# Edge groups of a graph-network kernel: padding to tiles of 128 edges, and groups of two blocks put last

## The diff under test

Each block's list is padded to a multiple of 128 edges, so the worst case is 806 groups of 256. A group can then hold a tile of one block and a tile of the next. Such groups are put at the end: an order of the groups is computed on VectorE and TensorE, and the last 50 groups (`mixed`) handle two blocks, with two matmuls for the features, two sums (the second in `ps_e`) and two additions to `acc`; they all use the bank `ps_x` for features. SyncE reads the order and copies each group's indices and places from SBUF to SBUF, in place of GpSimd's copy. The sort runs its last step too, since the order of edges within 256 now matters. Groups 750 to 805 are written out. Declarations, and lines that only pass on arguments, are cut.

```diff
...
 GROUPS = -(-(E + BLOCKS * (GROUP - 1)) // GROUP)
-RUN = (E + BLOCKS * (GROUP - 1)) // GROUP
+RUN = -(-((E + BLOCKS * (P - 1)) // P) // TILES)
+MIXED = RUN - BLOCKS - 1
...
 PAD_ROW = -(-REST // P)
-LOOPS = (RUN - SLOTS) // SLOTS
+LOOPS = (MIXED - 3) // SLOTS
...
 +    run_place = key[0]
+    past, order = (sdst[:, k * GROUPS:(k + 1) * GROUPS].bitcast(F32) for k in range(2))
...
     ps_blk = [ps_x_flat[:, 0:GROUPS // 2], ps_e[:, 0:GROUPS // 2]]
+    ps_next = ps_x_flat[:, GROUPS // 2:GROUPS // 2 + RUN - MIXED]
+    ps_sums = [ps_s, ps_e[:, 0:VCOLS]]
...
     ENDS = ((0, BLOCKS * 2 // 3), (BLOCKS * 2 // 3, BLOCKS))
-    LAST_STEP = TILES.bit_length() - 1
+    LAST_STEP = 0
...
         return isinstance(g, int)
+    def mixed(g):
+        return fixed(g) and g >= MIXED
+    def feat_bank(g, u):
+        return ps_f[0 if mixed(g) else u % 2]
+    def added(g):
+        return 2 * (g + 1) - MIXED if mixed(g) else g + 1
...
 +        def indices(g, u):
+            at = sp.value_load(order_row[0:1, bass.ds(g, 1)], min_val=0, max_val=GROUPS - 1)
+            if not (fixed(g) and g < SLOTS):
+                sp.wait_ge(s_x, g - SLOTS + 1)
+            sp.dma_start(idx[:, u, :], sdst[:, bass.ds(at * TILES, TILES)]).then_inc(s_idx[u], 16)
+            sp.dma_start(run_place[:, bass.ds(g * TILES, TILES)],
+                         splace[:, bass.ds(at * TILES, TILES)]).then_inc(s_idx[u], 16)
+            return at
+        sp.wait_ge(s_blkrow, 1)
+        sp.wait_ge(s_sdst, 1)
+        sp.wait_ge(s_splace, 1)
+        first_at = [indices(g, g % SLOTS) for g in HEAD]
...
         sp.wait_ge(s_nout, 48)
-        sp.wait_ge(s_blkrow, 1)
         sp.wait_ge(s_pout, 16)
-        def load(g, u):
+        def load(g, u, at):
...
             sp.dma_start(place_bc[:, u, :],
-                         place_flat[bass.ds(g * GROUP, GROUP)].rearrange("(o n) -> o n", o=1)
+                         place_flat[bass.ds(at * GROUP, GROUP)].rearrange("(o n) -> o n", o=1)
                          .to_broadcast([P, GROUP])).then_inc(s_in[u], 16)
+            if mixed(g):
+                n = g - MIXED
+                blk_b = sp.value_load(blk_next[0:1, n:n + 1], min_val=0, max_val=BLOCKS)
+                sp.dma_start(hblk_b[:, u, :], hsrc_d[bass.ds(blk_b * P, P), :]).then_inc(s_inb[u], 16)
         for g in HEAD:
-            load(g, g % SLOTS)
+            load(g, g % SLOTS, first_at[g])
...
             for u in range(SLOTS):
-                load(index(i, u), u)
+                at = indices(index(i, u), u)
+                load(index(i, u), u, at)
         for g in TAIL:
-            load(g, g % SLOTS)
+            at = indices(g, g % SLOTS)
+            load(g, g % SLOTS, at)
...
         pool.partition_all_reduce(w_all[:, :], w_abs[:, :], P, RMAX).then_inc(s_wmaxa, 1)
-        pool.wait_ge(s_sdst, 1)
         pool.wait_ge(s_nout, 48)
-        def stage_index(g, i, u):
-            if not (fixed(g) and g < SLOTS):
-                pool.wait_ge(s_rows[u], i * 32)
-            pool.tensor_copy(idx[:, u, :], sdst[:, bass.ds(g * TILES, TILES)]).then_inc(s_idx, 1)
-        def gather(g, u):
+        def gather(g, i, u):
...
                 pool.wait_ge(s_wgt, g - (SLOTS - 1))
-            pool.wait_ge(s_idx, g + 1)
+            pool.wait_ge(s_idx[u], (i + 1) * 32)
...
             if not (fixed(g) and g + SLOTS - 1 >= RUN):
-                gather(g + SLOTS - 1, (u - 1) % SLOTS)
-            if not (fixed(g) and g + SLOTS >= RUN):
-                stage_index(g + SLOTS, i + 1, u)
+                gather(g + SLOTS - 1, i + (u + SLOTS - 1) // SLOTS, (u - 1) % SLOTS)
...
         for g in range(SLOTS - 1):
-            stage_index(g, 0, g)
-            gather(g, g)
-        stage_index(SLOTS - 1, 0, SLOTS - 1)
+            gather(g, 0, g)
...
         dve.wait_ge(s_total, 1)
-        link(dve.tensor_scalar(grp_i[:, :], ps_s_bank[:, 0:BUCKETS], float(GROUP - 1), None, ALU.add))
-        link(dve.tensor_scalar(grp_i[:, :], grp_i[:, :], GROUP.bit_length() - 1, None, ALU.logical_shift_right))
+        link(dve.tensor_scalar(grp_i[:, :], ps_s_bank[:, 0:BUCKETS], float(P - 1), None, ALU.add))
+        link(dve.tensor_scalar(grp_i[:, :], grp_i[:, :], P.bit_length() - 1, None, ALU.logical_shift_right))
...
         dve.tensor_scalar(pad_act[:, :], iota_row[:, :], sigma[:, 0:1], None, ALU.mult)
-        link(dve.scalar_tensor_tensor(need[:, :], groups[:, BLOCKS:BUCKETS], float(GROUP),
+        link(dve.scalar_tensor_tensor(need[:, :], groups[:, BLOCKS:BUCKETS], float(P),
...
         link(dve.tensor_tensor_scan(ends[:, :], ones[:, 0:BLOCKS], groups[:, 0:BLOCKS], 0.0, ALU.mult, ALU.add))
-        link(dve.tensor_tensor(ends[:, :], ends[:, :], ident[:, 0:BLOCKS], ALU.mult))
-        link(dve.tensor_reduce(end_col[:, :], ends[:, :], AX.X, ALU.add))
-        dve.tensor_scalar(iota_group[:, :], iota_group[:, :], end_col[:, 0:1], None, ALU.is_ge).then_inc(s_past, 1)
+        link(dve.tensor_copy(ends_i[:, :], ends[:, :]))
+        link(dve.tensor_scalar(ends_i[:, :], ends_i[:, :], 1, None, ALU.bitwise_and))
+        link(dve.tensor_copy(odd[:, :], ends_i[:, :]))
+        link(dve.scalar_tensor_tensor(valid[:, :], groups[:, 0:BLOCKS], 0.0, odd[:, :], ALU.is_gt, ALU.mult))
+        dve.tensor_copy(marks[:, 0, :], ends[:, :])
+        dve.tensor_tensor(twice[:, :], ends[:, :], odd[:, :], ALU.subtract)
+        dve.tensor_scalar(away[:, :], valid[:, :], -2.0 * T, 2.0 * T + 1, ALU.mult, ALU.add)
+        link(dve.tensor_tensor_scan(rank[:, :], ones[:, 0:BLOCKS], valid[:, :], 0.0, ALU.mult, ALU.add))
+        every = rank[:, BLOCKS - 1:BLOCKS]
+        link(dve.scalar_tensor_tensor(marks[:, 1, :], twice[:, :], 0.5, rank[:, :], ALU.mult, ALU.subtract))
+        link(dve.tensor_tensor(marks[:, 1, :], marks[:, 1, :], away[:, :], ALU.add))
+        link(dve.tensor_scalar(marks[:, 2, :], rank[:, :], every, float(RUN - 1), ALU.subtract, ALU.add))
+        link(dve.tensor_tensor(marks[:, 2, :], marks[:, 2, :], valid[:, :], ALU.mult))
+        link(dve.tensor_scalar(marks[:, 3, :], twice[:, :], 0.5, every, ALU.mult, ALU.subtract))
+        link(dve.tensor_tensor(marks[:, :, :], marks[:, :, :],
+                               ident[:, 0:BLOCKS].unsqueeze(1).to_broadcast([P, 4, BLOCKS]), ALU.mult))
+        link(dve.tensor_reduce(mark[:, :], marks[:, :, :], AX.X, ALU.add))
+        dve.tensor_scalar(extra[:, :], iota_group[:, MIXED:RUN], -1.0, mark[:, 3:4], ALU.mult, ALU.add)
+        link(dve.tensor_scalar(past, iota_group[:, :], mark[:, 1:2], None, ALU.is_ge))
+        link(dve.scalar_tensor_tensor(extra[:, :], iota_group[:, MIXED:RUN], mark[:, 2:3], extra[:, :],
+                                      ALU.is_equal, ALU.mult))
+        dve.tensor_tensor(past[:, MIXED:RUN], past[:, MIXED:RUN], extra[:, :], ALU.add).then_inc(s_past, 1)
...
             turn += 1
+            halves = [slice(half * (GROUPS // 2), (half + 1) * (GROUPS // 2)) for half in range(2)]
...
                 dve.wait_ge(s_blkp, 1)
-                for half in range(2):
-                    last = dve.tensor_copy(blk_row[:, half * GROUPS // 2:(half + 1) * GROUPS // 2], ps_blk[half])
+                for half, mine in enumerate(halves):
+                    last = dve.tensor_tensor(order[:, mine], ps_blk[half], iota_group[:, mine], ALU.add)
+                link(last)
+                dve.tensor_copy(order_row[:, :], order)
+                link(dve.tensor_scalar(extra[:, :], order[:, MIXED:RUN], 2.0, 1.0, ALU.mult, ALU.add))
+                dve.tensor_scalar(past_b[:, :], extra[:, :], mark[:, 0:1], None, ALU.is_ge)
+                dve.tensor_scalar(past, order, 2.0, mark[:, 0:1], ALU.mult, ALU.is_ge).then_inc(s_past, 1)
+            elif t == 2:
+                dve.wait_ge(s_blkp, 2)
+                dve.tensor_copy(blk_next[:, :], ps_next)
+                for half, mine in enumerate(halves):
+                    last = dve.tensor_copy(blk_row[:, mine], ps_blk[half])
...
                               ALU.bitwise_and).then_inc(s_sdst, 1)
-            link(dve.tensor_scalar(splace_i[:, a:z], key_i[1 - k][:, a:z], PLACE_BIT, 255,
+            link(dve.tensor_scalar(key_i[k][:, a:z], key_i[1 - k][:, a:z], PLACE_BIT, 255,
                                    ALU.logical_shift_right, ALU.bitwise_and))
-            dve.tensor_copy(splace[:, a:z], splace_i[:, a:z]).then_inc(s_splace, 1)
+            dve.tensor_copy(splace[:, a:z], key_i[k][:, a:z]).then_inc(s_splace, 1)
...
             dve.wait_ge(s_in[u], (i + 1) * 32)
+            if mixed(g):
+                dve.wait_ge(s_inb[u], (i - (MIXED - u + SLOTS - 1) // SLOTS + 1) * 16)
...
                                      ALU.max, ALU.subtract).then_inc(s_hid, 1)
-        def add_up(g, blk):
+        def blocks_of(g):
+            blks = [dve.value_load(blk_row[0:1, bass.ds(g, 1)], min_val=0, max_val=BLOCKS)]
+            if mixed(g):
+                n = g - MIXED
+                blks.append(dve.value_load(blk_next[0:1, n:n + 1], min_val=0, max_val=BLOCKS))
```

(119 more changed lines are left out.)

## What the kernel has to compute

```python
h = maximum(layernorm(x), 0)
e = concatenate([h[src], h[dst]], axis=-1)                  # E x 128
g1 = lrelu(einsum('ef,hgf->heg', e, gate_w1))               # 4 x E x 64
alpha = lrelu(einsum('heg,hog->heo', g1, gate_w2))          # 4 x E x 1
a = node_vec[dst][None, :, None] * exp(alpha)
rowsum = segment_sum(a, src)                                # 4 x N x 1
m1 = lrelu(einsum('ef,hgf->heg', e, msg_w1))                # 4 x E x 128
beta = lrelu(einsum('heg,hog->heo', m1, msg_w2))            # 4 x E x 64
out = x + mean over heads of segment_sum(a / rowsum[src] * beta, src)
```

## Baseline

| | before |
|---|---|
| median of 3 runs | 4062.99 us |
| lowest and highest run | 4062.77 and 4063.01 us |
| profiled execution's own time | 4063.09 us |
| its span in the profile | 4061.3 us |
| TensorE matmuls busy | 3678.8 us, 91% |
| VectorE busy | 3823.0 us, 94% |
| ScalarE busy | 3537.8 us, 87% |
| GpSimd busy | 3016.5 us, 74% |
| chain of work that ended last | TensorE 90%, VectorE 7%, ScalarE 2% |
| mean granted TensorE clock | 0.959 of full speed |

### Profiler output for the unedited kernel

How to read it: one execution, slowest core, us unless ns; L and a number is a source line. 1 busy time by engine, 2 the same in 40 slices (tenths; PEclk the granted TensorE clock), 3 DMA queues, 4 the chain that set the end, 5 groups by cost and what they waited for, 6 DMA issues and landing times.

```text
span 4061.3 us, 165448 instructions
## 1 busy us (share of the span) xinstructions
PE 3678.8 (91%) x52605; PEld 3379.6 (83%) x52605; DVE 3823.0 (94%) x8135; ACT 3537.8 (87%) x7957; POOL 3016.5 (74%) x3336
## 2 busy tenths in 40 slices
PE   1211999999999999999999999999999999999996
PEld 0211899999999999999999999999999999999995
DVE  8999899999999999999999999999999999999998
ACT  8432899999999999999999999999999999999996
POOL 0000788888888888888888888888888888888884
PEclk9555999999999999999999999999999999999998
DMA  1030222222222222222222222222222222222232
GB/s 38 0 30 9 47 38 38 39 37 38 38 38 38 37 38 38 38 38 38 39 38 38 38 38 38 37 38 38 38 38 37 39 38 38 38 38 39 38 38 30
DMA packets 323696, 147.04 MB, mean 36 GB/s; under 512 B 187338, under 2 KB 296851, under 8 KB 323667
## 3 DMA queue, kind: packets, MB, share of 16 engines
q0 software_dynamic: 53120, 55.35, 11.8%
q1 hardware_dynamic: 270226, 91.36, 10.5%
q10 hardware_dynamic: 320, 0.00, 0.0%
HBM read 140.59 MB, written 5.33 MB: 36 GB/s over the span
## 4 chain that ended last, share of the span: by engine, by line
PE 90%; DVE 7%; ACT 2%; issue 0%; DMA 0%; SPq 0%; POOL 0%; POOLq 0%; DVEq 0%; ACTq 0%
PE ps_b L1144 14%; PE ps_a L1125 13%; PE ps_a L1126 13%; PE ps_a L1127 13%; PE ps_s L1171 7%; PE ps_b L1133 5%; PE ps_s L1172 5%; PE ps_b L1135 5%; PE ps_b L1134 5%; PE ps_b L1152 4%; DVE key L699 3%; DVE key L700 3%; PE ps_e L1112 1%; PE ps_x L1112 1%; PE ps_e L1114 1%; PE ps_x L1114 1%
## 5 line engine op out<-in xcount | busy, mean ns | idle before, releaser
L436 POOL DMA_INDIRECT rows<-node_d,idx x1660 | 1631.4, 983 | 402.8 <-issue 395.0
L927 DVE SCALAR_TENSOR_TENSOR hid_lo<-ps_a,hid_hi 128x512 f16<-128x512 f32 x2490 | 1634.8, 685 | 151.9 <-ACT hid_hi L560 151.9
L560 ACT ACTIVATE hid_hi<-ps_a 128x512 f16<-128x512 f32 x2490 | 1396.9, 595 | 252.7 <-PE ps_a L1127 231.3
L1125 PE MATMUL ps_a<-feat,w_src 128*128 128x256 f16 x4980 | 1358.6, 273 | 0.9 <-DVE hid_lo L927 0.4
L1126 PE MATMUL ps_a<-feat,w_dst 128*128 128x256 f16 x4980 | 1358.6, 273 | 0.0
L1127 PE MATMUL ps_a<-feat,w_lo 128*128 128x256 f16 x4980 | 1358.5, 273 | 0.0
L443 POOL TENSOR_TENSOR vals<-beta,vals 128x512 f32<-128x512 f32 x830 | 956.3, 1152 | 204.3 <-DVE vals L945 117.0
L427 POOL COPY idx<-sdst 128x2 int32 (+1 forms) x830 | 424.9, 512 | 357.0 <-DVE sdst L910 352.7
L1135 PE MATMUL ps_b<-w_hi,hid_lo 128*128 128x64 f16 x6640 | 666.8, 193 | 0.0
L1134 PE MATMUL ps_b<-w_lo,hid_hi 128*128 128x64 f16 x6640 | 666.1, 193 | 0.0
L1133 PE MATMUL ps_b<-w_hi,hid_hi 128*128 128x64 f16 x6640 | 665.5, 192 | 0.0
(11 more groups left out here) (198 smaller groups left out, 7868.8 us busy)
## 6 DMA issues: line engine op xcount, KB each, us to landing
place_bc<-place_d SPq DMA_DIRECT2D x830, 64.0 KB
rows<-node_d,idx POOLq DMA_INDIRECT x1660
hblk<-hsrc_d SPq DMA_DIRECT2D x830, 32.0 KB
node_d<-node SPq DMA_DIRECT2D x1, 1625.0 KB, 21.0
hsrc_d<-node SPq DMA_DIRECT2D x2, 800.0 KB, 20.8
out_dram<-xc SPq DMA_DIRECT2D x1, 1024.0 KB
splace<-in_src_dram SPq DMA_DIRECT2D x1, 768.0 KB
sdst<-in_dst_dram SPq DMA_DIRECT2D x1, 768.0 KB
```

The source lines that it names most:

```text
L436: pool.indirect_dma_start(out=rows[:, u, t, :], out_offset=None, in_=node_d, in_offset=bass.IndirectOffsetOnAxis(ap=idx[:, u, t:t + 1], ax ...
L560: act.activation(hid_hi[:, s, c, :, :], ps_a[c][:, :, :], ACT.Relu).then_inc(s_hids, 1)
L927: dve.scalar_tensor_tensor(hid_lo[:, s, c, :, :].rearrange("p a g -> p (a g)"), ps_a_flat[c], 0.0, hid_hi[:, s, c, :, :].rearrange("p a g ...
L1125: pe.matmul(o, w1_src[:, 2 * c + k, :], feat[:, f, 0, :], start=True, stop=False)
```

## Expected

The prediction took TensorE's matmuls to bound ordinary groups at 4.34 us each, and VectorE the two-block groups and the start. 4063 - 104 + 12 + 11 = 3982 us, range 3970 to 4006 us.

## On the chip

The kernel now needs 1.8% less time.

The changed kernel takes 3989.02 us (median of 4 runs, 3988.54 to 3989.24) where the kernel before takes 4063.0 us beside it. The ratio is 0.9818, with a 95% interval of 0.9801 to 0.9835: the time falls by 74 us, or 1.8%, clear of the scatter of the runs.

The account below looks back on a forecast made before the run.

Parts of the forecast that it names:

- groups of two blocks: Last 50 groups: a second VectorE add makes VectorE set the pace, 0.13 to 0.35 us a group, 7 to 18 us, taken as 12.
- 24 groups fewer: Group loop: padding gives 806 groups where 830 ran, each worth 4.34 us of TensorE's time, so 104 us removed.
- start of the groups: Ahead of the groups, VectorE is the path: merge step, order operations and DMA issues together add 11 us.
- one more merge step: Sort ahead of the groups: 1664 columns as two VectorE operations of 832 columns, about 1.1 us each.
- the operations that make the order: Ahead of the groups: some four wide operations and some fifteen small ones add about 6 us.
- SyncE's issues: Ahead of the store of the places: twelve small DMA issues of 0.33 us add about 2 to 4 us.
- SyncE's queue: Every group: two transfers added to a queue issuing 0.67 us in each 4.34 us, counted as no cost.
- the added transfers and GpSimd's relief: Every group: index copies leave GpSimd, where nothing waited, and two transfers join another queue; neither is counted.
- The feared way to a slower kernel: 56 written-out groups: code fetch or SyncE's longer list stalls each over 1.5 us, giving 4066 us; chance of slower 0.04.

## Review

### Why the prediction held, and where two of its terms were off

The main cause of the 74 us is that 24 groups of 256 edges are gone. The program always runs its fixed worst case of groups, however many the edges fill, and that falls from 830 to 806. The kernel before with nothing but the count set to 806 took 3959.5 us where it took 4063.45, and 104.0 us / 24 is 4.33 us a group, which fits the 4.337 us from one group to the next (the cadence) in the traces before and after. The prediction had this term as 24 x 4.34 = 104 us, and it was right.

The prediction then added 23 us for what the change gives back: 12 for the groups of two blocks and 11 for the start. The runs and traces show 30 us. The fall is 1.8%, and the forecast's 3982 us would have been 2.0%; whoever asks for 2% before calling a kernel faster would call this one the same, to which the prediction gave a chance of 0.01.

| term | predicted | measured |
|---|---|---|
| 24 groups fewer | -104 | -104.0 |
| groups of two blocks | +12 | +19.4 |
| start of the groups | +11 | +10.5 |
| time | 3982 | 3989.0 |

**The groups of two blocks** were said to be paced by VectorE at 0.13 to 0.35 us above the 4.34 us, because of the second add (the upper end is 0.34 us by its own figures, 4.47 + 0.21 - 4.34). VectorE does set the pace, and from group 756 to 800 the cadence is 4.67 us, 0.33 us above. This is the term that was mis-sized: the middle of the range was taken, and what fills the range was named wrongly. With the second read of a block number into a register taken away, both adds kept, the cadence at first was 4.43 us. So the second add by itself costs 0.09 us a group, since VectorE had 0.2 us of idle time a group to pay it with, and the second read costs 0.24 us on top. VectorE is then busy 99% of the time, or 4.39 us a group, near to the 4.47 us that the prediction worked out for VectorE without any wait; with the read it is busy 95%. The prediction did not count the read at all. A read does not show as busy time, and the profile lists it as VectorE's queue: 0.30 us to fetch, 0.19 us of register work, and in the trace 0.62 to 0.64 us from the start of the first read to that of the second. Nothing behind them in the queue was issued meanwhile. The Trainium skill says in "PSUM — Partial Sum Buffer", section "Engine vs sequencer instructions", that VectorE's queue is strictly first in, first out and that sequencer-only instructions, such as those on semaphores, are a class of their own, executed on the sequencer. The trace agrees as to the order: in one such group the register work of the second read ends at 3828.32 us, and the next compare, which stands behind it, starts at 3828.89 us. The Trainium skill's "DMA: Bandwidth & Descriptors", section "Latency and other measured facts", gives a floor of about 600 ns for such a load; the record here is 300 ns by itself, and only with the register work behind it does it come near to that.

The other part of that term is the end: the last five gaps between adds sum to 21.4 us where they are 17.1 us with all groups handled as ordinary ones, 4.3 us more. The prediction had no such end. Treating all 50 as ordinary saved 19.4 us; by the adds in the two traces that is 14.9 for the 44 gaps from group 756 to 800, 0.6 ahead of them and 4.3 at the end, less 0.8 by which the first add came later in that run.

**The start** was taken as some 2 us for one more merge step (its operations put at 1.1 us each, where their own extrapolation gives 1.02 and the trace shows 0.94 to 1.03), 6 us for the operations that make the order, and 2 to 4 us for SyncE's issues. Its sum, 11 us, stands against 10.5 us at the first add (436.7 and 447.3 us; traces of kernels with the same start differ by up to 1.7 us there), but by luck, as errors both ways cancelled. The sort ends 4.2 us later and not 8 (407.67 against 403.45 us). The twelve copies of indices and places for the first six groups hold SyncE's queue from 407.75 to 419.25 us, 11.5 us and not 2 to 4, and the store of the places behind them, from which each group's load needs its share, starts 11.6 us after the sort where it started 1.8 us after it: the prediction counted the 0.33 us of an issue and left out the reads of registers, the computed addresses and that these copies take 0.50 to 0.54 us to issue. VectorE's first compare therefore came 14.1 us later (426.0 against 411.9 us), and of that 3.6 us were regained by the first add, because the gathers on GpSimd were done by then and its first multiply waited only for VectorE. With the store of the places put ahead of the copies the first compare came 9.6 us sooner and the time did not fall (3990.8 us): GpSimd's gathers, whose indices then came late, ended that stretch.

**SyncE's queue** was said to have room, with 0.67 us of issues in each 4.34 us. That step failed, though it cost little here. In an ordinary group after the change the queue waits 10.6 us in 100 us, or 0.46 us a group, and so needs 3.9 us of 4.34. In a group of two blocks it needs 4.88 us on the mean, does not wait at all, and falls behind from group to group: its copy of a group's indices is issued 49.6 us ahead of the group's add at group 756 and 39.8 us ahead at group 800, where with all groups ordinary it is 48.8 us. While VectorE takes 4.67 us the lead lasts. With VectorE relieved of its second read the time was 3982.5 us, with its second add gone too 3982.6 us, and only without SyncE's read and load for the second block as well did it reach 3968.2 us.

**In the ordinary groups** what was said to cost nothing did cost nothing: the added transfers and GpSimd's relief left the cadence at 4.337 us. The feared way to a slower kernel, stalls in 56 written-out groups, did not come: with all groups handled as ordinary ones the written-out groups took 4.34 us each, as in the loop. Another suspect falls too, the one bank that all groups of two blocks share for their features: it was in place in the run that reached 3968.2 us.

Open is what the 6.9 to 8.3 us are that pass between GpSimd's first gathers and its first multiply: 7.4 us in the kernel before, 8.3 us in it with 806 groups, 6.9 us in the changed kernel with the store put first, with no releaser that the profile shows. No run was made on them, nor on the single long issues of SyncE in the written-out groups, up to 1.47 us where the loop has 0.54 us at most.

### What to carry to other kernels

Where a program is written for the worst case, each round less is worth one cadence (here 4.33 us by the times and 4.337 us by the trace), even if the data never filled it. Count reads of registers and computed addresses as time of the queue they stand in: they are not in the busy shares, and SyncE's queue, whose issues add up to 39% of the time (1.70 of 4.34 us), was taken for 90% of it. When one engine sets the pace of a stretch by a few per cent, find the next limit before you relieve it: here the second limit took back all but 6.6 of the 19.4 us.

### What the runs showed that was not expected

- A second register read on VectorE's queue, laid on top of a second add of 128x261, cost 0.24 us a group, where the add before it had cost 0.09 us, as the add fell into idle time and the read did not. The read without the add was not run.
- Copying 128 x 2 words within SBUF takes SyncE 0.50 to 0.54 us to issue, longer than the 0.33 us of the 64 KB broadcast beside it.
- Two transfers more in each ordinary group (502,642 packets on SyncE's queue over the whole kernel where there were 270,226) did not change the cadence of 4.337 us.
- With its second read and second add gone VectorE took 4.34 us a group and SyncE's queue 4.95 us; the lead of six buffers hid that for sixteen groups, so the limit shows only late in the stretch.
